# The last four of sixteen images pass their last four stages as 2 + 1 + 1 instead of 2 + 2

### What does this kernel compute?

```python
x = x + L0(gn(x))   # focal modulation: three depthwise convolutions, gates, LayerNorm
x = x + L1(gn(x))   # gated MLP with rows quantised to fp8 steps
x = x + L2(gn(x))   # per-channel 7x7 convolutions, sigmoid gates, a scan of 8 steps
x = x + L3(gn(x))   # deformable 3x3 convolution

# L3, per image:
offsets = conv3x3(x, offset_w) + offset_b          # two per tap and pixel
val = gather of the 4 corners around each of 9 displaced taps, weighted
out = einsum('bhwkc,kcf->bhwf', val, kernel) + bias
```

### Which lines change?

The last group's parts become two images, one and one. The rest of the diff makes the code fit three parts: semaphore counts of the gap rows in C's double buffers (a part of one image fills only slot 0), and one more place at which ScalarE does a Deform copy between the moves of stage F.

```diff
-PARTS = parts_of([(NI,)] * (NGRP - 1) + [(2, 2)])
+PARTS = parts_of([(NI,)] * (NGRP - 1) + [(2, 1, 1)])
...
+def having(P, u):
+
+    return sum(1 for group in PARTS for Q in group if Q.turn <= P.turn and Q.n > u)
...
     def first(self, sp, P):
 
         S = self.S
-        for u in range(2):
+        for u in range(min(2, P.n)):
...
-            dve.wait_ge(x_in[u], 16 * (P.turn + 1) + 32 * nth(P, m))
+            dve.wait_ge(x_in[u], 16 * having(P, m % 2) + 32 * nth(P, m))
...
-            dve.wait_ge(q_in[u], 16 * (P.turn + 1) + 32 * nth(P, k))
+            dve.wait_ge(q_in[u], 16 * having(P, k % 2) + 32 * nth(P, k))
...
                 taps(0)
                 if not new:
                     between()
+            elif mid and not new:
+                between()
```

### What did one profiled run look like?

The page is one execution under the profiler, slowest core; times in us unless marked ns, Lnnn a source line. Parts: engine busy times, 40 slices in busy tenths (PEclk is TensorE's granted clock), DMA queues, the critical chain, the costliest instruction groups (busy, mean ns, idle before and its releaser), DMA issues. The chain is left out here.

```text
span 5258.8 us, 93067 instructions
## 1 busy us (share of the span) xinstructions
PE 2991.7 (57%) x39604; PEld 2613.1 (50%) x39604; DVE 3301.5 (63%) x4084; ACT 1722.4 (33%) x3209; POOL 2849.2 (54%) x2614
## 2 busy tenths in 40 slices
PE   2873235659744466669744467658753664365333
PEld 2872125559633355559633356548633554254222
DVE  4347853575688765675688765675786558645333
ACT  1223434722234335621234235522231433234000
POOL 1000000366557656665566656677776777567776
PEclk9975655569767676759766665769866666666555
DMA  6541164557633475668533475668736663555333
GB/s 168 116 88 28 30 127 134 146 145 187 155 98 97 125 203 161 174 143 187 137 99 106 126 199 158 176 149 202 166 112 175 184 176 105 148 173 155 102 106 93
DMA packets 777013, 730.67 MB, mean 139 GB/s; under 512 B 575279, under 2 KB 677071, under 8 KB 771967
## 3 DMA queue, kind: packets, MB, share of 16 engines
q1 hardware_dynamic: 652183, 384.82, 31.6%
q0 software_dynamic: 124416, 339.90, 22.3%
HBM read 603.07 MB, written 138.36 MB: 141 GB/s over the span
## 5 line engine op out<-in xcount | busy, mean ns | idle before, releaser
L2237 POOL DMA_INDIRECT e_gb<-corner_table,e_idx x2592 | 2834.5, 1094 | 2390.3 <-DMA e_cws<-cw_all 1034.1
L2299 DVE TENSOR_TENSOR e_vw<-e_gb,e_pc 128x1024 f32<-128x1024 f32 x576 | 770.7, 1366 | 600.1 <-DMA e_gb<-corner_table,e_idx 579.7
L2265 PE MATMUL e_pv<-shifts,e_vw 128*128 128x128 f32 x2768 | 551.1, 370 | 311.0 <-DVE e_vw L2306 310.9
L2265 PEld LDWEIGHTS e_pv<-shifts,e_vw 128*128 128x128 f32 x2768 | 456.7, 194 | 343.7 <-DVE e_vw L2306 320.2
L518 PE MATMUL e_pw<-wk,e_vt 128*64 128x64 f32 (+1 forms) x2880 | 328.7, 287 | 449.2 <-DVE e_xr L2317 264.9
L518 PEld LDWEIGHTS e_pw<-wk,e_vt 128*64 128x64 f32 (+1 forms) x2880 | 282.5, 194 | 512.7 <-issue 293.3
L2275 ACT ACTIVATE e_vt<-e_pv 128x512 f32<-128x512 f32 x288 | 182.2, 633 | 756.6 <-PE e_pw L2265 742.6
L532 PE MATMUL b_p<-b_x,b_tt 100*100 100x96 f32 x4096 | 376.2, 251 | 2.0 <-ACT b_x L846 2.0
L532 PEld LDWEIGHTS b_p<-b_x,b_tt 100*100 100x100 f32 x4096 | 371.0, 169 | 2.4 <-issue 2.4
L519 PE MATMUL e_pw<-wk,e_vt 128*64 128x64 f32 (+1 forms) x2880 | 330.0, 288 | 0.0
L2306 DVE TENSOR_TENSOR e_vw<-e_vw 128x1152 f32<-128x1152 f32 x230 | 324.9, 1413 | 8.0
(11 more groups left out here) (310 smaller groups left out, 7053.2 us busy)
## 6 DMA issues: line engine op xcount, KB each, us to landing
e_gb<-corner_table,e_idx POOLq DMA_INDIRECT x2592
d_px<-x_halo SPq DMA_DIRECT2D x32, 1152.0 KB
corner_table<-f_xn SPq DMA_DIRECT2D x128, 288.0 KB
b_tt<-zl_copies SPq DMA_DIRECT2D x128, 273.0 KB
b_tt<-zl_copies SPq DMA_DIRECT2D x128, 195.0 KB, 3.8
f_xall<-xpad SPq DMA_DIRECT2D x10, 2400.0 KB
x_halo<-d_xo SPq DMA_DIRECT2D x128, 144.0 KB
d_wd<-wd_rows SPq DMA_DIRECT2D x8, 1890.0 KB
```

The source lines that it names most:

```text
L2237: nc.gpsimd.indirect_dma_start(self.gb[k][:, 4 * q:4 * q + 4, :].rearrange("p a c -> p (a c)"), None, T.table[m], off)\
L2265: last = nc.tensor.matmul(dst, vw[:, a, 2 * q:2 * q + nq, :].rearrange("p k c -> p (k c)"), T.ident[:, :], start=(a == 0), stop=(a == n - ...
L2299: v.tensor_tensor(dst, self.gb[k][:, 4 * k0:4 * k1, :].rearrange("p (k a) c -> p k a c", a=4), bc(w, [128, k1 - k0, 4, C], 3), ALU.mult).t ...
```

### How fast was the old version?

| | |
|---|---|
| median of three runs | 5256.31 us |
| profiled execution, its own time | 5260.56 us |
| its span | 5258.8 us |
| VectorE (DVE) busy | 3301.5 us, 63% |
| TensorE (PE) busy | 2991.7 us, 57% |
| GpSimd (POOL) busy | 2849.2 us, 54% |
| ScalarE (ACT) busy | 1722.4 us, 33% |
| the 2592 gathers on GpSimd | 2834.5 us, 1094 ns each |
| mean granted TensorE clock | 0.687 |

### What was predicted before the run?

GpSimd's gathers were taken to bound the tail and the first single passage. From 4302 us on, 432 + 355 + 237 = 1024 us against 957 us, 67 us more: 5323 us, 1.3% slower, range 5270 to 5365 us.

### Did it help?

Run time went up by 0.68%.

The changed kernel takes 5290.45 us (median of four runs) where the kernel before took 5252.48 us in the same comparison: 1.0068 times as long, 95% interval 1.0048 to 1.0089. It is slower, by about 38 us; 5323 us was forecast.

What follows compares the result with a forecast made beforehand.

Steps and rivals of the forecast that it cites:

- The tail: Behind the last stage: 18 of 36 tiles at 11.6 us go, so 446 us become 237 us, 209 us less.
- The first single passage: First last part of one image: 34 tiles of images 12 and 13 at 12.7 us make it 432 us.
- the scaled stages: Last part of two images, 511 us, scaled by planned weight from 543 to 375 units: about 353 us per single part.
- The second single passage: Second last part of one image: with 18 tiles it stays near 355 us, from scaling the last part of two.
- The way to the other side: Gathers slip between stage waits, both single parts take 353 us: 14 us less, 5242 us; faster by over 0.3%: chance 0.10.
- The fixed price of a passage: From the store behind L to D's first convolution: 82 us of transfers and norms in a row, paid by each part.

### Why was the prediction right about the direction and too high in the size?

**What made the kernel slower.** Splitting the last two images into two passages through the stages saves 200 us of tail (the tiles that are left behind the last stage) and costs 228 us in the stages. A passage is measured here from the last store of corner weights of the one before, the last thing that it stores, to its own last one. The cost has two halves, and both kernels, run once more with all 72 Deform tiles of the last four images moved behind the stages, part them. There a single image's passage takes 285 us, two images' 418 us, so a further passage costs 150 us bare. This is the larger half, but alone it is less than the tail gives. The other 78 us are the tiles': they lengthen the stages by 527.5 - 418.2 = 109.3 us before and by 755.9 - 568.5 = 187.4 us after. What turned the gain into a loss is the first single passage, into which the plan crowds 34 tiles, those of images 12 and 13: it takes 431.7 us, 147 us over its bare length, and its gathers set that time. Two runs show it. With five gathers a tile in place of nine for those two images, and all other work in place, it took 361 us and the kernel 5229.81 us. With the same tiles spread evenly over both single passages the two took 703 us in place of 756, the tail took 6 us more, and the kernel 5240.34 us, 0.9962 times the kernel before.

GpSimd's account of that passage is nearly full: 320.55 us of gathers, 90.8 us in the 0.3 us between them and 20.8 us of waiting for VectorE make the 432 us. Fewer gathers also move fewer bytes, so the runs alone don't part GpSimd's own time from the transfers'; this account is what speaks for GpSimd's.

```profile
4299.00:4731.00 432.00, 193.92 (x2386) 162.76 (x2386) 241.01 (x261) 105.67 (x203) 320.55 (x305) 0.63 0.53 148
```

No other engine was busy for more than 241 of the 432 us, and the DMA engines for 0.53 of them. The Trainium skill, DMA: Bandwidth & Descriptors, section SWDGE vs HWDGE vs iDMA, says that for such transfers a GpSimd core computes the descriptors in software; the trace agrees in that each gather holds GpSimd for 0.95 us in the median, up to 3.08 us, apart from the transfer itself.

**The tail: right.** It was said that 18 of 36 tiles at 11.6 us would go from the end and leave 237 us; it is 235 us.

**The first single passage: right in reason, and in size by two errors that cancel.** It was said that 34 tiles at 12.7 us, from gathers of 1.11 us and 0.3 us between them, would make it 432 us and not the 353 us of the scaled stages. It took 426 us by the same cuts and 431.7 us from store to store, and the run with five gathers a tile bears out the reason. But a gather took 320.55 / 305 = 1.05 us and not 1.11 us, which is 19 us less over the passage, and GpSimd waited 20.8 us for VectorE, which the sum had at nothing. That these two made up for each other was luck.

**The second single passage: the step that failed, in its size.** It was put near 355 us by scaling the whole last passage of two, 511 us, with the planned weights, 375 to 543 units. It took 324 us. (These 511 us reach from 4302 to 4813 us; the passage from store to store is 527.5 us.) The weights are a good scale for the bare stages, 284 to 418 us, or 0.68 for 0.69. But the passage scaled was not bare: the 35 tiles in it cost 109 us, and 0.69 of that is 75 us, while the second single passage has only 19 tiles, and they cost 324.2 - 283.6 = 40.6 us. Bare stages and tiles should have been scaled apart. This one term is 31 of the 39 us by which the sum (1024 us from 4302 us on, against 985 us) was too high; the first passage has 6 us of it and the tail 2 us.

**The way to the other side** was said to be two single passages of 353 us each and an end at 943 us, 14 us ahead of the kernel before. The change as made didn't come there, since the plan crowds the tiles. With the tiles spread evenly over both single passages these took 345 and 358 us, and passages and tail 945 us: that way was open, and what shut it was where the plan puts the tiles, not what the stages cost.

**The fixed price of a passage: a wrong reading, though no term of the sum.** It was said that from the store behind the MLP to the first convolution of stage D there are 82 us of transfers and norms in a row, and that each part pays them. The 82 us ran from the second image's store at 4556.5 us to 4639.0 us, but the convolutions had begun at 4610.5 us, and 39 of the 82 us were gathers of tiles and their weighting. The bare passages show the real price: from the (first) store to the first convolution a single image takes 63 and 62 us, two images 81 us, so a further passage pays 44 us there; 57 us more of the 150 lie ahead of that store and 49 us behind that convolution. One part of it is a matter of order: D's weights, 3.8 MB, are loaded around the patches that the convolutions wait for. With that load issued ahead of the store of the normed image, and so well ahead of the patches, the way from store to first convolution fell from 70 to 60 us in the second single passage, the passage by 8.5 us, and the kernel took 5262.58 us.

### What carries over to other kernels?

A smaller last portion shortens the tail, and pays for one more passage: measure both, the passage with nothing beside it, here 200 us against 150 us. Then look at what ran in the background of the passage, for a shorter passage with the same background work runs at the background's rate: divide its work by the time that is left before counting the gain, and spread it anew. Before a line of the chain of waits is called the first of its kind, look up when the engine's first instruction of that kind began. When one passage is scaled to another, scale the bare stages and the background work apart.

### What did the runs show of the hardware?

What a tile costs in the stages is far from constant. Over the bare length of the passage (tiles are gathers divided by nine, by five where that many were left):

| passage | us | tiles | us a tile | cost of a tile, us | GpSimd's wait for VectorE, us |
|---|---|---|---|---|---|
| first single, as changed | 431.7 | 34 | 12.7 | 4.3 | 21 |
| first single, tiles spread evenly | 345.4 | 26 | 13.5 | 2.4 | 29 |
| second single, tiles spread evenly | 358.0 | 26 | 13.7 | 2.8 | 35 |
| of two, kernel before | 527.5 | 35 | 15.1 | 3.1 | 79 |
| second single, as changed | 324.2 | 19 | 17.0 | 2.1 | 69 |
| first single, five gathers a tile | 360.6 | 34 | 10.6 | 2.2 | 119 |

The dearest tiles are those of the passage in which GpSimd waited least. The others aren't in the order of their spacing (15.1 us a tile cost more than 13.5), and why stays open. A tile alone in the tail takes 11.6 us.

While D's weights were loaded in the first single part (they were issued at 4517.8 and 4522.3 us, with the patches between), the chain shows a gather that took 31.8 us to land; the others on this part's chain took 2.6 to 11.1 us.

```profile
4405.47 4.68 DMA e_gb<-corner_table,e_idx
...
4526.99 31.78 DMA e_gb<-corner_table,e_idx
...
4582.57 2.68 DMA e_gb<-corner_table,e_idx
...
4619.74 11.14 DMA e_gb<-corner_table,e_idx
```

With the weights loaded earlier, issued from 4485.8 us on, the late gather stands beside them there too:

```profile
4492.07 21.05 DMA e_gb<-corner_table,e_idx
```

The same page and section of the Trainium skill says that each DMA engine goes round-robin between the queues of GpSimd's transfers and the others; a gather that lands late beside a load from the other queue fits it, and the late gather moved when the load was moved, but no run here took the load away from beside the gathers.
